# Expert rows of a mixture-of-experts layer: plain scatters to one line per (token, pick), and unsplit fp32 products

## The chip, the cores and the metric

One Trainium2 chip, and one of its cores. The metric is the device time of the program in microseconds (us), from the execution's start to its end. The kernel is one program; nothing runs on other cores.

## The reference, cut to what matters

4096 tokens of 256 values go through an attention to 64 context rows per sequence and then through a layer of 32 experts, of which each token picks 8. Both are added to their input.

```python
x = x + attention(layernorm(x), ctx, ctx)            # 64 sequences of 64 tokens, 32 heads of 8

def ffn(h):                                          # h = layernorm(x), T = 4096 rows of 256
    probs = softmax(h @ gate_w)                      # 32 experts
    w, sel = top_k(probs, 8);  w = w / sum(w)
    # per expert, in the order of the tokens, at most C = 2048 rows
    g = einsum('ech,ehi->eci', xg, w_gate)           # 256 -> 96
    u = einsum('ech,ehi->eci', xg, w_up)
    y = einsum('eci,eih->ech', silu(g) * u, w_down)  # 96 -> 256
    out = zeros(T + 1, 256).at[t_slot].add(w_slot * y)
    return out[:T]
x = x + ffn(layernorm(x))
```

## The kernel before

Everything is written by hand for the five engines, with semaphores. It has three stages.

**First stage, attention and routing.** A tile is 128 tokens (two sequences), and there are 32 tiles. The loop body is `frame`; each engine has its own, and the tiles overlap over up to six frames. SyncE (SP) issues the loads of x and the context, the expert weights w_gate and w_up of one expert per frame (into `stage`), and writes to DRAM: three lots of 128 x 256 zeros (L450) and the attention's result x1 (L454) go to four accumulators `acc`, 4096 + 128 rows each. ScalarE (ACT) casts the stage to `w_gu_hi` (L597) and VectorE (DVE) forms the remainder `w_gu_lo` (L900): each weight is kept as a sum of two fp32r numbers. For each tile DVE takes the eight largest logits, and from running counts an index `slot` into `table` for each pick. GpSimd (POOL) scatters the tile's normalized rows eight times into `table` (L524, an indirect DMA); a row carries 256 values, 32 expert weights and the token's number (289 words). Each expert has a region of its own in `table`, so its rows stand together.

**Middle.** DVE works out how many tiles of 128 rows each expert has and which expert tile n belongs to; the numbers go to rows of SBUF (L969 to L971), from where engines read them into registers. ACT loads w_down (L676) and casts it (L681), DVE forms the remainder (L980). SP and ACT write a block of pad rows behind each expert's last row (L476, L690). Pad rows point to the accumulators' rows from 4096 on.

**Second stage, expert products.** There are 288 tiles of 128 rows in 144 steps of two (`NS`), and each engine's `frame_b` is staggered: in frame s, PE transposes the rows of step s+1 (L1173, four transposes), multiplies step s by gate and up (L1185), step s-2 by down (L1200), and transposes step s-1's inner values (L1208). Gate and up have six products per tile, 128 rows deep and 192 columns wide: two halves of the 256 inputs, and for each hi x hi, hi x lo and lo x hi. Down has three per tile, 96 deep and 256 columns wide. ACT casts the transposed rows to hi (L698), applies silu (L704), copies y (L713) and casts the inner values' transposes (L718). DVE picks the row's expert weight (L991, L1001), forms the remainders (L1004, L1020), multiplies (L1013), and copies the token numbers to `targets` (L1029). POOL adds the 128 rows of y of each tile to `acc` by an indirect DMA with addition (L567), one `acc` after another in turn, and waits for an accumulator's earlier addition before the next to it. SP loads the rows of a step from `table` with two DMAs (L491) into one of four buffers, released by `x_turned` and `tokens_made`. Once in four steps PE and SP read the coming steps' numbers into registers (a load at the helper's line L128).

**Tail.** When every addition has landed, SP loads the four accumulators in 8 rounds of 4 x 512 KB (L505), DVE adds them with three additions of 128 x 1024 (L1037, L1038, L1043), and ACT stores each round's result (L727).

## Time and profile before

| | |
|---|---|
| time, median of 3 runs | 1081.08 us (1077.84 to 1083.36) |
| span of the profiled execution | 1076.7 us |
| PE / weight loads / DVE / ACT / POOL busy | 72% / 67% / 65% / 50% / 68% |
| moved by DMA | 183.5 MB, 170 GB/s in the mean |
| read from HBM / written | 80.7 MB / 102.0 MB |
| mean granted TensorE clock | 0.862 of full speed |

The profile's page gives shares of the whole span. The stages differ, so the rows below are read by stage: the first runs to about 441 us, when POOL has issued the last scatter to the table, the second starts near 470 us and ends at 1019 us, and the tail takes the rest. In rows of the timeline the first column is the start and the second the duration, and the brackets hold the idle time of the engine just before, with what ended it. PEld is the loading of weights into PE, which runs beside the products. SPq, ACTq and PEq are the queues that issue DMAs and register operations.

### The profile page before, as it was taken

The page shows a single profiled execution, that of the slowest core. Times are in us where ns is not written, and L with a number is a line of the kernel's source. Part 1 is how long each engine was busy: PE and PEld are TensorE (multiplying, and loading weights), DVE is VectorE, ACT ScalarE, POOL GpSimd, SP SyncE. Part 2 cuts the span into 40 slices and gives each one's busy share as a digit, 9 for nine tenths or more (in the row PEclk, how much of TensorE's full clock was granted, in tenths as well). Part 3 has the DMA queues.
Part 4 walks back from the last instruction along what each step waited for, and adds up shares of the span by engine and source line. Part 5 has one row for each costly group of instructions (what it writes and reads, how often), then busy time and mean ns, then how long its engine had stood idle before and what let it go on. Part 6 is the DMA issues. An engine that isn't in the chain of part 4 may idle for free.

```text
span 1076.7 us, 28521 instructions
## 1 busy us (share of the span) xinstructions
PE 773.1 (72%) x7182; PEld 719.0 (67%) x7183; DVE 699.0 (65%) x2461; ACT 541.4 (50%) x1195; POOL 728.3 (68%) x586
## 2 busy tenths in 40 slices
PE   5888887988798852059888787979788887978100
PEld 4787777877687741048787787869787877878100
DVE  4888888888878853336656565756566565665055
ACT  5876777677778720225444453535444453544000
POOL 0047777677767776308888888888888888888600
PEclk9988999799979975569989898999989898999555
DMA  3345666566556544969888888988888888887698
GB/s 102 106 153 182 192 193 204 168 193 202 194 174 194 193 145 127 253 157 161 150 148 157 144 154 141 164 141 158 150 150 155 146 153 146 159 149 118 94 407 337
DMA packets 168891, 183.52 MB, mean 170 GB/s; under 512 B 49264, under 2 KB 155504, under 8 KB 168816
## 3 DMA queue, kind: packets, MB, share of 16 engines
q0 software_dynamic: 53760, 75.66, 39.3%
q1 hardware_dynamic: 108400, 97.37, 30.7%
q10 hardware_dynamic: 6656, 9.71, 3.0%
q14 instruction: 56, 0.46, 0.2%
q8 instruction: 19, 0.31, 0.1%
HBM read 80.66 MB, written 102.01 MB: 170 GB/s over the span
## 4 chain that ended last, share of the span: by engine, by line
issue 17%; DMA 16%; PE 14%; POOL 8%; DVE 3%; SPq 2%; ACT 1%; POOLq 1%; DVEq 0%; ACTq 0%
DMA acc<-y,targets 12%; PE psum L1185 8%; POOL acc L567 5%; PE psum L1200 4%; DMA part<-acc 3%; POOL table L524 3%; PE psum L1173 2%; DVE x_t_lo L1004 1%; ACT y L713 1%; SPq L476 1%; PE psum L1208 1%; SPq L505 1%; DMA out<-part 1%; DMA table<-pad_row 1%; DVE weights L991 0%
## 5 line engine op out<-in xcount | busy, mean ns | idle before, releaser
L567 POOL DMA_INDIRECT acc<-y,targets x288 | 447.4, 1553 | 127.7 <-issue 67.1
L524 POOL DMA_INDIRECT table<-row,slot x256 | 255.1, 996 | 86.6 <-issue 83.0
L1185 PE MATMUL psum<-w_gu_hi,x_t_hi 128*128 x576 | 175.5, 305 | 64.9 <-DVE x_t_lo L1004 63.6
L1185 PEld LDWEIGHTS psum<-w_gu_hi,x_t_hi 128*128 128x128 f32 x576 | 117.1, 203 | 79.5 <-issue 78.4
L1185 PE MATMUL psum<-w_gu_lo,x_t_hi 128*128 x576 | 164.9, 286 | 0.0
L1185 PE MATMUL psum<-w_gu_hi,x_t_lo 128*128 x576 | 164.9, 286 | 0.0
L1173 PE MATMUL psum<-con,rows 128*128 128x128 f32 x576 | 92.7, 286 | 67.1 <-DMA rows<-table 46.5
L704 ACT ACTIVATE gated<-psum 128x192 f32<-128x192 f32 x144 | 47.7, 331 | 178.3 <-PE psum L1185 176.4
L713 ACT COPY y<-psum 128x512 f32<-128x512 f32 x144 | 84.4, 586 | 85.5 <-PE psum L1200 59.3
L1173 PEld LDWEIGHTS psum<-con,rows 128*128 128x128 f32 x576 | 70.0, 147 | 75.0 <-issue 70.8
L1185 PEld LDWEIGHTS psum<-w_gu_hi,x_t_lo 128*128 128x128 f32 x576 | 117.4, 204 | 0.0
L1185 PEld LDWEIGHTS psum<-w_gu_lo,x_t_hi 128*128 128x128 f32 x576 | 117.3, 204 | 0.0
L698 ACT CAST x_t_hi<-psum 128x512 fp32r<-128x512 f32 x144 | 85.2, 591 | 51.3 <-PE psum L1173 51.1
L1004 DVE TENSOR_TENSOR x_t_lo<-psum,x_t_hi 128x512 fp32r<-128x512 f32 x144 | 98.0, 681 | 1.9 <-ACT x_t_hi L698 1.7
L991 DVE SCALAR_TENSOR_TENSOR weights<-con,expert_of,rows 128x32 f32<-128x32 f32 x288 | 60.5, 249 | 59.5 <-issue 31.4
L1020 DVE TENSOR_TENSOR h_t_lo<-psum,h_t_hi 96x256 fp32r<-96x256 f32 x144 | 60.2, 418 | 52.2 <-ACT h_t_hi L718 51.7
L1064 PE MATMUL psum<-k_t,q_t 128*128 128x256 f32 x512 | 92.2, 332 | 0.0
L1200 PE MATMUL psum<-w_dn_hi,h_t_hi 96*128 x288 | 89.5, 311 | 3.2 <-DVE h_t_lo L1020 3.2
L1013 DVE SCALAR_TENSOR_TENSOR inner<-gated,weight,psum 128x96 f32<-128x96 f32 x288 | 76.4, 306 | 23.4 <-ACT gated L704 13.3
L1029 DVE COPY targets<-tokens 128x2 uint32 (+1 forms) x144 | 28.5, 198 | 96.4 <-DMA acc<-y,targets 69.8
L1075 PE MATMUL psum<-con,s_sub 128*128 128x128 f32 x512 | 80.8, 309 | 6.5 <-DVE s_sub L766 5.0
L1200 PE MATMUL psum<-w_dn_hi,h_t_lo 96*128 x288 | 84.4, 293 | 0.0
(118 smaller groups left out, 1761.3 us busy)
## 6 DMA issues: line engine op xcount, KB each, us to landing
rows<-table SPq DMA_DIRECT2D x288, 144.5 KB
part<-acc SPq DMA_DIRECT2D x32, 512.0 KB, 11.2
acc<-zeros SPq DMA_DIRECT2D x100, 128.0 KB
acc<-y,targets POOLq DMA_INDIRECT x288
x_q<-x SPq DMA_DIRECT2D x32, 128.0 KB
x_r<-x SPq DMA_DIRECT2D x32, 128.0 KB
acc<-x SPq DMA_DIRECT2D x32, 128.0 KB
table<-row,slot POOLq DMA_INDIRECT x256
```

The source lines that it names most:

```text
L524: pool.indirect_dma_start(out=table[:, :], out_offset=bass.IndirectOffsetOnAxis(ap=slot[u.r][:, k:k + 1], axis=0), in_=row[u.r][:, :], in_ ...
L567: pool.indirect_dma_start(out=acc[a][:, :], out_offset=bass.IndirectOffsetOnAxis(ap=targets[s.r][:, i:i + 1], axis=0), in_=y[s.r][:, i, :] ...
L698: act.copy(x_t[0][f.r % 2][:, :, :, :].rearrange("p i c t -> p (i c t)"), x_t_p[f.r % 2]).then_inc(x_hi, 1)
L713: act.copy(y[b.r][:, :, :].rearrange("p i e -> p (i e)"), y_p[b.r % 2]).then_inc(y_copied, 1)
L991: last = dve.scalar_tensor_tensor(out=weights[f.r % 2][:, i, :], in0=cc("number"), scalar=expert_of[:, bass.ds(f.n * 2 + i, 1)], in1=rows[ ...
L1004: dve.tensor_tensor(x_t[1][f.r % 2][:, :, :, :].rearrange("p i c t -> p (i c t)"), x_t_p[f.r % 2], x_t[0][f.r % 2][:, :, :, :].rearrange(" ...
L1013: last = dve.scalar_tensor_tensor(out=inner[s.r % 2][:, i, :], in0=gated[s.r % 2][:, i, :], scalar=weight[s.r % 2][:, i:i + 1], in1=gu_p[s ...
L1064: last = pe.matmul(scores_p[u][:, 2 * P * n:2 * P * (n + 1)], q_t[s.r][:, 2 * jp + gp, S * b:S * b + P], k_t[s.r][:, 2 * jp + b, :, :].rea ...
L1075: last = pe.transpose(scores_p[u][:, n * P:(n + 1) * P], flat[:, n * P:(n + 1) * P], ident)
L1173: last = pe.transpose(x_t_p[f.r % 2][:, (2 * i + c) * P:(2 * i + c + 1) * P], rows[f.r][:, i, c * P:(c + 1) * P], ident)
L1185: last = pe.matmul(gu_p[s.r % 2][:, 2 * I * i:2 * I * (i + 1)], x_t[xp][s.r % 2][:, i, c, :], w_gu[wp][:, c, bass.ds(at * (2 * I), 2 * I)] ...
L1200: last = pe.matmul(y_p[b.r % 2][:, i * E:(i + 1) * E], h_t[hp][b.r % 2][:, i, :], w_dn[wp][:, bass.ds(at * E, E)], start=(n == 0), stop=(n ...
```

## The change

The four accumulators give way to one array `parts` of 4096 x 8 rows: one line for each pick of each token. POOL writes the expert rows there with a plain indirect DMA instead of one that adds. The line is token x 8 + rank, and the rank is the number of this token's table keys that are larger than the row's own: a table row now carries the token's eight keys too (297 words instead of 289), and DVE counts them. Pad rows get a target past the end, which a bounds check drops. `parts` is zeroed in the first stage, 1 MB per tile in one DMA, since a pick beyond an expert's capacity has no row. x1 is kept in SBUF for all tiles and no longer written to DRAM.

The tail loads 32 tiles of 1 MB; DVE sums the eight lines of a token in three halvings, POOL adds x1, and ACT stores four tiles at a time.

All expert products take plain fp32 operands: two per tile for gate and up, one for down. The casts and the remainders, of weights and of transposed rows, are gone, with the buffer `stage`; w_gate and w_up are loaded straight to their place, and w_down at the start of the kernel instead of in the middle. The rings of `frame_b` are counted by eights, with the buffers' own numbers of 2 and 4 kept.

```diff
-ROW = E + NX + 1
+KEYS = E + NX
+ROW = KEYS + K + 1
...
-    acc = [nc.dram_tensor(f"acc{i}", (T + P, E), F32, kind="Internal").ap() for i in range(NACC)]
+    parts = nc.dram_tensor("parts", (T * K, E), F32, kind="Internal").ap()
...
-                if due(e.n - 1):
-                    sp.wait_ge(gu_lo, e.n - 1)
                 for m, w in enumerate((w_gate, w_up)):
-                    sp.dma_start(stage[e.r][:, :, I * m:I * (m + 1)],
+                    sp.dma_start(w_gu[:, :, bass.ds(e.n * (2 * I) + I * m, I)],
...
-                    for a in range(1, NACC):
-                        sp.dma_start(acc[a][bass.ds(t.n * P, P), :], zeros[:, :]).then_inc(zero_out, 16)
-                if t.at(-1).within(NT):
-                    u = t.at(-1)
-                    sp.wait_ge(x1_made, u.n + 1)
-                    sp.dma_start(acc[0][bass.ds(u.n * P, P), :], x1[u.r][:, :]).then_inc(x1_out[u.r], 16)
+                    sp.dma_start(parts[bass.ds(t.n * (P * K), P * K), :].rearrange("(p h k) e -> p h (k e)", p=P, k=2),
+                                 zeros[:, :].unsqueeze(1).broadcast_to([P, K // 2, 2 * E])).then_inc(zero_out, 16)
...
-            for a in range(NACC):
-                sp.dma_start(acc[a][T:T + P, :], zeros[:, :]).then_inc(zero_out, 16)
+            for g in range(NGRP):
+                wide = slice(WG * E * g, WG * E * (g + 1))
+                sp.dma_start(w_dn[:, wide].rearrange("i (e h) -> i e h", h=E),
+                             w_down[WG * g:WG * g + WG, :, :].rearrange("e i h -> i e h")).then_inc(weights_in, 16)
...
                 if due(s.n - 3):
                     sp.wait_ge(x_turned, s.n - 3)
-                if due(s.n - 3):
-                    sp.wait_ge(tokens_made, s.n - 3)
+                    sp.wait_ge(targets_made, s.n - 3)
...
+            for n in range(NT):
+                if n >= NPART:
+                    sp.wait_ge(totals, n - NPART + 1)
+                sp.dma_start(part[n % NPART][:, :], parts[n * P * K:(n + 1) * P * K, :].rearrange("(p k) e -> p (k e)", p=P)
+                             ).then_inc(part_in[n % NPART], 16)
...
-                    a = (2 * s.r + i) % NACC
-                    if due(16 * (s.q * 2 + s.r // 2)):
-                        pool.wait_ge(added[a], 16 * (s.q * 2 + s.r // 2))
-                    pool.indirect_dma_start(out=acc[a][:, :],
+                    pool.indirect_dma_start(out=parts[:, :],
                                             out_offset=bass.IndirectOffsetOnAxis(ap=targets[s.r][:, i:i + 1], axis=0),
-                                            in_=y[s.r][:, i, :], in_offset=None,
-                                            compute_op=ALU.add).then_inc(added[a], 16)
+                                            in_=y[s.slot(4)][:, i, :], in_offset=None, bounds_check=T * K - 1,
+                                            oob_is_err=False).then_inc(put[2 * s.slot(4) + i], 16)
...
+            for n in range(NT):
+                g = n // CR
+                pool.wait_ge(totals, n + 1)
+                if n % CR == 0 and g >= 2:
+                    pool.wait_ge(out_done[g % 2], 16 * (g // 2))
+                pool.tensor_tensor(done[g % 2][:, n % CR, :], total[n % 4][:, :], x1[:, n * E:(n + 1) * E],
+                                   ALU.add).then_inc(finished, 1)
...
+                    dve.tensor_tensor(higher[f.slot(2)][:, :, :], rows[f.slot(4)][:, :, KEYS:KEYS + K],
+                                      own_key[:, bass.ds(f.n * 2, 2)].unsqueeze(2).broadcast_to([P, 2, K]),
+                                      ALU.is_gt).then_inc(higher_made, 1)
...
+                    dve.tensor_reduce(rank[f.slot(2)][:, :], higher[f.slot(2)][:, :, :], AX.X,
+                                      ALU.add).then_inc(rank_made, 1)
...
+                    dve.tensor_tensor(targets[f.r][:, :], rank[f.slot(2)][:, :], rows[f.slot(4)][:, :, ROW - 1],
+                                      ALU.add).then_inc(targets_made, 1)
...
+            for n in range(NT + 2):
+                if n < NT:
+                    a = part[n % NPART]
+                    dve.wait_ge(part_in[n % NPART], 16 * (n // NPART + 1))
+                    dve.tensor_tensor(a[:, 0:4 * E], a[:, 0:4 * E], a[:, 4 * E:8 * E], ALU.add).then_inc(fours, 1)
...
-                        todo = [(c, xp, wp) for c in range(2) for xp, wp in ((0, 0), (0, 1), (1, 0))]
-                        for n, (c, xp, wp) in enumerate(todo):
-                            last = pe.matmul(gu_p[s.r % 2][:, 2 * I * i:2 * I * (i + 1)],
-                                             x_t[xp][s.r % 2][:, i, c, :],
-                                             w_gu[wp][:, c, bass.ds(at * (2 * I), 2 * I)],
-                                             start=(n == 0), stop=(n == len(todo) - 1))
+                        for c in range(2):
+                            last = pe.matmul(gu_p[s.slot(2)][:, 2 * I * i:2 * I * (i + 1)], x_t[s.slot(2)][:, i, c, :],
+                                             w_gu[:, c, bass.ds(at * (2 * I), 2 * I)], start=(c == 0), stop=(c == 1))
...
-                        todo = ((0, 0), (0, 1), (1, 0))
-                        for n, (hp, wp) in enumerate(todo):
-                            last = pe.matmul(y_p[b.r % 2][:, i * E:(i + 1) * E], h_t[hp][b.r % 2][:, i, :],
-                                             w_dn[wp][:, bass.ds(at * E, E)], start=(n == 0), stop=(n == 2))
+                        last = pe.matmul(y_p[b.slot(2)][:, i * E:(i + 1) * E], h_t[b.slot(2)][:, i, :],
+                                         w_dn[:, bass.ds(at * E, E)], start=True, stop=True)
```

## Rows read from the trace of the kernel before

**Rows 1.** Windows: stretch and length, busy us (instructions) by engine, granted clock, DMA share, GB/s.

```profile
200.00:300.00 100.00, 82.55 (x985) 74.98 (x984) 83.92 (x281) 74.98 (x162) 74.10 (x77) 0.91 0.60 189
...
700.00:800.00 100.00, 80.81 (x626) 76.53 (x624) 59.69 (x239) 44.29 (x105) 83.53 (x55) 0.93 0.87 149
...
1020.00:1076.00 56.00, 0.00 (x0) 0.00 (x0) 28.68 (x24) 0.00 (x0) 0.00 (x0) 0.50 0.94 374
```

**Rows 2.** Page, costliest groups: busy us, mean ns, idle before and what ended it.

```profile
L567 POOL DMA_INDIRECT acc<-y,targets x288 | 447.4, 1553 | 127.7 <-issue 67.1
L524 POOL DMA_INDIRECT table<-row,slot x256 | 255.1, 996 | 86.6 <-issue 83.0
```

**Rows 3.** Timeline of POOL at 703 us: start, duration, instruction, idle before.

```profile
702.93 1.55 POOL L567 DMA_INDIRECT acc<-y,targets  x1 [0.30 <-issue]
```

**Rows 4.** The line L567: durations in ns (least, median, most), first and last start.

```profile
L567 POOL DMA_INDIRECT acc<-y,targets x288: 1552/1552/1610, 481.7 to 1015.1; - x144
```

**Rows 5.** Timeline of PE, 477 to 485 us: where its parts begin.

```profile
477.82 0.34 PE L1185 MATMUL psum<-w_gu_hi,x_t_hi 128*128 x1
...
479.22 0.30 PE L1200 MATMUL psum<-w_dn_hi,h_t_hi 96*128 x1
...
479.97 0.38 PE L1208 MATMUL psum<-con,inner 128*96 128x128 f32 x2
...
480.19 0.60 PE L1173 MATMUL psum<-con,rows 128*128 128x128 f32 x4
480.54 0.34 PE L1185 MATMUL psum<-w_gu_hi,x_t_hi 128*128 x1
...
482.68 0.38 PE L1208 MATMUL psum<-con,inner 128*96 128x128 f32 x2
...
484.11 0.35 PE L1185 MATMUL psum<-w_gu_hi,x_t_hi 128*128 x1
```

**Rows 6.** Timeline of POOL: scatters to the table at 203 and at 432 us.

```profile
203.44 0.96 POOL L524 DMA_INDIRECT table<-row,slot  x1 [0.30 <-issue]
...
432.35 1.99 POOL L524 DMA_INDIRECT table<-row,slot  x1 [0.31 <-issue]
```

**Rows 7.** Timeline of PE in the middle: six unsplit fp32 products, clock at 0.50.

```profile
419.65 2.93 PE L1154 MATMUL psum<-con,values 128*128 128x128 f32 x12 [5.75 <-DVE pad_f L965]
```

**Rows 8.** The line L128, PE's sequencer: register loads, durations in ns.

```profile
L128 PEldq TENSOR_LOAD <-tile_experts x37: 846/988/1183, 469.0 to 996.4; - x37
```

**Rows 9.** Page, costliest groups: remainders on DVE.

```profile
L1004 DVE TENSOR_TENSOR x_t_lo<-psum,x_t_hi 128x512 fp32r<-128x512 f32 x144 | 98.0, 681 | 1.9 <-ACT x_t_hi L698 1.7
```

**Rows 10.** DMA queues at 700 to 800 us (first two), then 100 to 300 us.

```profile
q0 software_dynamic: 7751, 7.06, 58.3%
q1 hardware_dynamic: 7509, 7.72, 28.0%
...
q0 software_dynamic: 6533, 20.13, 29.0%
...
table<-row,slot POOLq DMA_INDIRECT x136
```

**Rows 11.** Timeline of PE: the first gate product.

```profile
471.68 0.52 PE L1185 MATMUL psum<-w_gu_hi,x_t_hi 128*128 x1
```

**Rows 12.** Timeline of the tail: SP's first loads, and DVE's sums of the last two rounds.

```profile
1018.97 8.35 SPq L505 DMA_DIRECT2D part<-acc  x16
...
1063.58 1.22 DVE L1037 TENSOR_TENSOR part<-part,part 128x1024 f32<-128x1024 f32 x1 [2.62 <-DMA part<-acc]
...
1069.87 1.22 DVE L1037 TENSOR_TENSOR part<-part,part 128x1024 f32<-128x1024 f32 x1 [2.60 <-DMA part<-acc]
```

**Rows 13.** The line L948: an addition-like operation of 128 x 512 on DVE.

```profile
L948 DVE TENSOR_TENSOR count_le<-count,con x1: 693/693/693, 415.3 to 415.3; 128x512 f32<-128x512 f32 x1
```

**Rows 14.** Waits, 100 to 380 us: who waited for whom, us, times, longest.

```profile
ACT row L627 <- DVE shift L891: 56.1, 24, 2.6
...
DVE logits L907 <- PE psum L1139: 34.8, 23, 2.3
```

More of the change, by code:

```diff
@@ L43 @@
 SCALE = float(D) ** -0.5
-NACC = 4
 VC = D + 1
@@ L94, in n, with slot, turn @@
         return self.q * self.ring + self.r
+    def slot(self, m):
+        return self.r % m
+    def turn(self, m):
+        return self.q * (self.ring // m) + self.r // m
     def within(self, count):
@@ L167, in build @@
         key_base = sb("key_base", [P, NX])
-        w_gu = [sb(f"w_gu_{x}", [P, 2, NX * 2 * I], F32R) for x in ("hi", "lo")]
+        w_gu = sb("w_gu", [P, 2, NX * 2 * I])
+        w_dn = sb("w_dn", [I, NX * E])
+        x1 = sb("x1", [P, NT * E])
+        zeros = sb("zeros", [P, 2 * E])
+        own_key = sb("own_key", [P, NCH * P])
         tile_rows = sb("tile_rows", [1, NCH * P], I32)
@@ L180, in build @@
         sb = allocate(phase_a)
-        stage = [sb(f"stage{i}", [P, 2, 2 * I]) for i in range(2)]
         x_q = [sb(f"x_q{i}", [P, E]) for i in range(2)]
@@ L227, in build @@
         pad_f = sb("pad_f", [P, NX])
-        x1 = [sb(f"x1_{i}", [P, E]) for i in range(2)]
         row = [sb(f"row{i}", [P, ROW]) for i in range(4)]
-        zeros = sb("zeros", [P, E])
         slot = [sb(f"slot{i}", [P, 8], U32) for i in range(4)]
@@ L246, in build @@
         weights = [sb(f"weights{i}", [P, 2, NX]) for i in range(2)]
-        tokens = sb("tokens", [P, 2 * NS], U32)
-        targets = [sb(f"targets{i}", [P, 2], U32) for i in range(4)]
+        higher = [sb(f"higher{i}", [P, 2, K]) for i in range(2)]
+        rank = [sb(f"rank{i}", [P, 2]) for i in range(2)]
+        targets = [sb(f"targets{i}", [P, 2], U32) for i in range(8)]
         phase_b.close()
@@ L251, in build @@
         sb = allocate(phase_c)
+        NPART = 8
         CR = 4
-        NPART = 4
-        part = [[sb(f"part{i}_{a}", [P, CR * E]) for a in range(NACC)] for i in range(NPART)]
+        part = [sb(f"part{i}", [P, K * E]) for i in range(NPART)]
+        total = [sb(f"total{i}", [P, E]) for i in range(4)]
+        done = [sb(f"done{i}", [P, CR, E]) for i in range(2)]
         phase_c.close()
@@ L469, in _ @@
                 sp.wait_ge(sent[k], 16 * K * (NT // 4))
-            for k in range(2):
-                sp.wait_ge(x1_out[k], 16 * (NT // 2))
-            sp.wait_ge(tiles_known, 4)
             with sp.Fori(0, NX // 16) as e:
@@ L592, in frame @@
                     act.activation(ex[:, :], logits[:, :], ACT.Exp, bias=neg_top[:, 0:1]).then_inc(ex_made, 1)
-                if t.within(NX):
-                    act.wait_ge(stage_in[t.r], 32 * (t.q + 1))
-                    settle(act, turns)
-                    act.copy(w_gu[0][:, :, bass.ds(t.n * (2 * I), 2 * I)], stage[t.r][:, :, :]).then_inc(gu_hi, 1)
                 if front.within(NT):
@@ L626, in frame @@
                         act.wait_ge(sent[k.r], 16 * K * k.q)
-                    act.activation(row[k.r][:, 0:E], x1[rear.r][:, :], ACT.Identity, bias=shift[:, 0:1],
+                    settle(act, turns)
+                    act.activation(row[k.r][:, 0:E], x1[:, bass.ds(rear.n * E, E)], ACT.Identity, bias=shift[:, 0:1],
                                    scale=rstd[:, 0:1]).then_inc(row_normed, 1)
@@ L710, in frame_b @@
                     for i in range(2):
-                        if due(16 * (b.q * 2 + b.r // 2 - 1)):
-                            act.wait_ge(added[(2 * b.r + i) % NACC], 16 * (b.q * 2 + b.r // 2 - 1))
-                    act.copy(y[b.r][:, :, :].rearrange("p i e -> p (i e)"), y_p[b.r % 2]).then_inc(y_copied, 1)
+                        if due(16 * b.turn(4)):
+                            act.wait_ge(put[2 * b.slot(4) + i], 16 * b.turn(4))
+                    act.copy(y[b.slot(4)][:, :, :].rearrange("p i e -> p (i e)"), y_p[b.slot(2)]).then_inc(y_copied, 1)
                 if h.within(NS):
@@ L912, in frame @@
                         dve.wait_ge(sent[k.r], 16 * K * k.q)
[L913 to L914 removed]
+                    dve.tensor_scalar(row[k.r][:, ROW - 1:ROW], row[k.r][:, ROW - 1:ROW],
+                                      float(4 * P * K), None, ALU.add).then_inc(row_named, 1)
                 if front.within(NT):
@@ L1031, in _ @@
-            run_frames(dve, frame_b, 4, -1, 4, NS - 12, NS, unroll=16)
-            for n in range(T // P // CR):
-                a = part[n % NPART]
-                dve.wait_ge(part_in[n % NPART], 16 * NACC * (n // NPART + 1))
-                dve.tensor_tensor(a[0][:, :], a[0][:, :], a[1][:, :], ALU.add).then_inc(half_sum[0], 1)
-                dve.tensor_tensor(a[2][:, :], a[2][:, :], a[3][:, :], ALU.add).then_inc(half_sum[1], 1)
-                if due(n + 1):
-                    dve.wait_ge(half_sum[0], n + 1)
-                if due(n + 1):
-                    dve.wait_ge(half_sum[1], n + 1)
-                dve.tensor_tensor(a[0][:, :], a[0][:, :], a[2][:, :], ALU.add).then_inc(summed, 1)
+                if f.within(NS):
+                    dve.wait_ge(rank_made, f.n + 1)
+                    for i in range(2):
+                        if due(16 * (f.turn(4) - 1)):
+                            dve.wait_ge(put[2 * f.slot(4) + i], 16 * (f.turn(4) - 1))
+                    dve.tensor_tensor(targets[f.r][:, :], rank[f.slot(2)][:, :], rows[f.slot(4)][:, :, ROW - 1],
+                                      ALU.add).then_inc(targets_made, 1)
```

232 lines of the change are left out of this document (96 added, 136 removed).

## The prediction

> **What bounds the kernel now.** I read the windows first, to split the span by stage, then the costliest groups, and then short stretches of the timeline of the engine that is never idle.
>
> The windows [rows 1] show three stages. In attention and routing (to about 441 us) DVE and PE are busy over 80%. In the expert products (about 470 to 1017 us) POOL is busy exactly 83.5 us of every 100, PE 81 and DVE 60, and this sameness is the mark of the bound. In the tail nearly only DMA works, at 374 GB/s with its ends included. The groups [rows 2] name POOL's work: 288 scatter-adds of 1553 ns against 256 plain scatters of the first stage with 996 ns. The timeline of POOL [rows 3] shows a scatter-add of 1.55 us behind 0.30 us of issue, and the next starts 1.86 us later: 3.71 us for a step of two row tiles, 144 x 3.71 = 535 us. POOL issues them from 481.7 to 1015.1 us [rows 4]: 533 us, so this is what sets the stage. PE comes next: where POOL does not hold it, its step takes 2.72 us (first gate product at 477.82, the next at 480.54) [rows 5].
>
> **The scatters.** A scatter without addition is costed by the plain one of the first stage: 0.96 us and 0.30 us of issue, 1.27 us from one to the next [rows 6], so 2.53 us per step. No row shows one with a bounds check, or one to 1 KB lines. Its price lies between 0.96 us (or a little below, since the row here is shorter) and the 1.55 us of the add form. I take 0.96, because the table's scatter differs least: same 128 rows per instruction, same indices from SBUF, no addition. POOL would then want 144 x 2.53 = 364 us and no longer sets the pace.
>
> **What is late next: PE.** The step at 477.82 gives its parts [rows 5]: twelve gate and up products from 477.82 to 479.22, six down products to 479.97, two transposes of 0.11 each to 480.19, then four transposes to 480.54. An unsplit fp32 product is two passes: 6 products at L1154 show 12 instructions in 2.93 us [rows 7]. One of those takes about (2.93 - 0.42) / 11 = 0.228 us for 128 columns while the clock is at 1.2 GHz, which is 2.1 cycles per column. Since a weight load goes with each, that row bounds the streaming from above only; from below it is the 0.11 to 0.12 us from one product of L1185 to the next at 2.4 GHz (twelve in 1.40 us) [rows 5]. Scaled at 2.1 cycles to 2.4 GHz, a pass of 192 columns takes 0.17 us and one of 256 columns 0.23. Gate and up: 8 passes, 0.16 to 0.17 each, 1.33 us (before 1.40). Down: 4 passes, 0.22 each, 0.89 us (before 0.75). The step becomes 2.72 - 0.07 + 0.14 = 2.79, and I take 2.85 since the bound from above is nearer to a plain reading of the row. The ends: 0.83 us less if passes stay at 0.11 (12 x 0.11 = 1.32 in place of the 2.15 they took until now; the step is then 1.9 us and POOL's 2.53 decides), and 3.0 at 0.18 and 0.25.
>
> Every fourth step PE's sequencer reads the expert numbers from SBUF, 0.99 us [rows 8]. In the trace this isn't hidden: after the transposes at 482.68 the next gate product starts at 484.11, 1.43 us later, where the step before had 0.57 (479.97 to 480.54): 0.86 us lost [rows 5]. Unsplit, PE gets half as many products for the same time, so its sequencer can be further ahead: I take 0.5 us of the 0.86, that is 0.13 per step, with 0 and 0.25 as ends. Step: 2.85 + 0.13 = 2.98 us, call it 3.0.
>
> The rest of a step fits beside it. ACT keeps its four operations (0.59, 0.33, 0.59, 0.37: 1.9 us). DVE loses the two subtractions of 0.68 and 0.42 us [rows 9] and the copies of tokens, and gets one comparison, one reduction of 16 values and one addition, each near the 0.22 us of small operations: about 1.7 us. DMA: a load of rows took 28.0% of 16 engines x 100 us over 53 issues, 8.5 engine-us, and a scatter-add 17.0; a plain scatter of the first stage took 29.0% x 16 x 200 / 136 = 6.8 [rows 10]. A step then wants 2 x (8.5 + 6.8) = 31 engine-us, 1.9 us on 16 engines. The load of rows is now released by the targets, at the end of DVE's step rather than its middle; four buffers leave it about three steps, 9 us, ahead of PE.
>
> Start of the stage: first product at 471.68 [rows 11]. I take 1.5 us off, for the middle (below): 470.2. PE runs 146 steps to the last down product: 146 x 2.98 = 435, so 905. Then the copy of y (0.6), two scatters (2.5) and the landing (in the trace 1018.97, when the tail begins, less 1015.1 + 1.56: 2.3 [rows 4, 12]): 911 us, against 1018.97 now: 108 us earlier.
>
> **The tail.** Now 8 rounds load 16.8 MB and write 4.2 MB; from round to round it takes 6.29 us (1063.58 to 1069.87) [rows 12], for 2.62 MB, 417 GB/s. DMA sets this pace, since DVE's three sums take 3.7 of the 6.29. Afterwards 33.6 MB come in and 4.2 MB go out: 37.7 MB / 417 = 90.5 us. The fixed part is what the tail has today beyond its bytes: 1018.97 to the end at 1076.7 is 57.7, less 21.0 MB / 417 = 50.3, so 7.4 us; with one more sum and POOL's addition at the very end, 8. Tail 98.5, 41 us more than today. Below, DVE's three sums per tile are 1.22 for 1024 columns, 0.69 for 512 and 0.41 for 256 [rows 12, 13], 2.3 us beside 90.5 / 32 = 2.83 of DMA. POOL's addition of 128 x 256 has no row; from below it is as fast as DVE's 0.41, from above three times that. Either end is hidden, except once at the end.
>
> DVE and POOL both read SBUF here. The Trainium skill, SBUF — State Buffer, section "SBUF: two separate sides", says that a DVE operation with two SBUF inputs and a GpSimd operation that reads SBUF exclude each other for a whole instruction. By that the two would go in turn, 2.3 + 0.4 to 1.2 us per tile, and the tail would be up to 32 x 0.7 = 22 us longer. No row of the trace shows such a pair, so it is an end of the tail's cost that I keep out of the sum. DMA: Bandwidth & Descriptors, section "Where 436 GB/s comes from", of the Trainium skill puts the HBM side at about 358 GB/s, by which the tail's bytes would take 105 us; this trace has 417 over the same kind of loads, and I go by the trace.
>
> **The first stage.** DVE's subtraction L900 and ACT's copy L597 (some 0.55 us each) go, once per tile. DVE's next operation is the copy of the logits, for which it waits for PE 34.8 us in 23 tiles, 1.5 each [rows 14]: that wait absorbs L900. ACT waits 56.1 us for the shift, 2.3 a tile. So nothing is gained, at most 0.7 us a tile (the step is 11.8 us there, POOL's eight scatters and the power want 11.1), 20 us as an end (136 scatters in 200 us are 17 tiles [rows 10]; eight of 1.27 us and a power of 0.74 with its issue are 11.1). Against it stand the zeros, 1 MB per tile in one DMA where four of 128 KB were: 0.5 MB more, 1.3 us of DMA at 417 GB/s per 11.8 us, where the queues are 60% busy [rows 1]; and w_down, 3.1 MB, ahead of the first loads at 13 us, some 8 us of DMA of which the prefetch by three tiles covers most. I take 0, with -10 and +12. In the middle, w_down is no longer loaded between 424 and 444 us; POOL's scatter of 1.99 us at 432.35 [rows 6] and two more lose their excess, 2 us; pads and rows are 297 words instead of 289, +0.6. Sum -1.5. The extra line of own_key (0.5 us on DVE) falls into POOL's last scatters.
>
> **Sum.** 1076.7 - 108 + 41 = 1009.7 us of span (the -1.5 is within the 108). The median of the runs is 1081.1, 4.4 above the profiled span; with this added, 1014. For the rivals the same 4.4 is added.
>
> **Rivals.**
> 1. POOL sets the pace (PE's passes are cheaper than I read, near 0.11 us): 144 x 2.53 = 364 and 10 us of lead, then 98.5: about 470 + 374 + 4 + 98.5 + 4.4 = 951 us. For it: the products at L1154 are hidden by weight loads of nearly the same length. Against: 192 and 256 columns are streamed twice. 0.13.
> 2. PE is dearer: 3.2 to 3.4 us per step, from a clock of 0.93 as now between 600 and 800 us [rows 1], or from the number loads not hidden. 1045 to 1075 us. 0.15.
> 3. The plain scatter of results costs POOL as much as the add form (bounds check, 1 KB lines): the stage stays at 535 us and the longer tail comes on top, 1076.7 - 1.5 + 41 + 4.4 = 1121. This is the slower side; it decides from (41 - 1.5) / 144 = 0.27 us saved per step, that is if a scatter takes over 1.42 us. Against it: the first stage's 0.96. 0.08.
> 4. The tail goes slower (an exclusion of DVE and POOL, or the 1 KB lines of the output): +10 to +22, 1025 to 1036. 0.08, within the range.
>
> **How the numbers follow.** The forecast (990 to 1035) has 0.56, the rivals 0.13, 0.15, 0.08 and 0.08. Range 950 to 1065: it leaves out rival 3 and the far ends of 1 and 2. Faster by over 0.5% (about what a measurement tells from no change): 0.90; slower by over 0.5%: 0.08; within: 0.02.
>
> **What would show it.** The scatter of results at 0.96 us with POOL idle before it on ACT's y; PE busy near 95% with a step of 3.0 us; passes of L1185's successor 0.16 to 0.17 us apart; the tail 98 us at some 415 GB/s; the first stage ending within 10 us of 445. Wrong if the scatter is over 1.4 us, if PE waits for rows, or if the first stage stretches with the zeros.

## The result, and the profile after

The kernel after takes 1014.49 us in the median of four runs (1011.45 to 1020.26), the kernel before, beside it on the same chip, 1082.22. The ratio is 0.9367, with the 95% interval [0.9329, 0.9404]. The profiled execution spans 1018.4 us where that of before spans 1076.7. In both kernels a time is some 1.9 us above its span, so this profile is of the slowest of the four runs. In some executions of a kernel the granted clock is lower throughout and the time longer; the profile of the kernel without zeros, below, is of such a one (1027.84 us, mean clock 0.824), and its median is that of its other three runs.

Windows of the kernel after (stretch and length, busy us (instructions) of PE, PEld, DVE, ACT and POOL, granted clock, DMA share, GB/s):

```profile
200.00:300.00 100.00, 80.36 (x948) 72.84 (x946) 80.27 (x283) 69.65 (x149) 71.10 (x74) 0.91 0.71 236
...
700.00:800.00 100.00, 98.61 (x621) 91.15 (x620) 45.01 (x277) 58.03 (x137) 67.98 (x69) 1.00 0.61 187
800.00:900.00 100.00, 99.38 (x630) 92.50 (x630) 45.43 (x280) 58.74 (x140) 68.28 (x71) 1.00 0.62 188
...
920.00:1018.00 98.00, 0.00 (x0) 0.00 (x0) 83.14 (x96) 0.00 (x0) 44.02 (x32) 0.50 0.92 378
```

In the expert products the bound has moved. POOL's even 83.5 us of every 100 [rows 1] is now 68, and PE is busy 98.6 to 99.4. The share of DMA there fell from 0.87 to 0.61, though it moves more (187 for 149 GB/s): an addition in DRAM cost the DMA engines more than its bytes.

The page's groups of the kernel after show the scatters, PE's products, and where DVE waits:

```profile
L556 POOL DMA_INDIRECT parts<-y,targets x288 | 284.1, 986 | 170.3 <-issue 107.3
L518 POOL DMA_INDIRECT table<-row,slot x256 | 252.2, 985 | 88.9 <-issue 85.6
L1158 PE MATMUL psum<-w_gu,x_t 128*128 x1152 | 212.2, 327 | 0.0
L987 DVE SCALAR_TENSOR_TENSOR inner<-gated,weight,psum 128x96 f32<-128x96 f32 x288 | 77.6, 311 | 189.2 <-ACT gated L687 189.1
```

L556 answers to L567 of [rows 2]: 986 ns where the add form took 1553. It has a bounds check and 1 KB lines, and its mean is that of L518 in the same kernel, without the check (985 ns); by the medians (986 ns and, below, 963) the check and the lines cost 0.02 us at most. L987 shows how much slack DVE has now: it waits 189 us for ACT, which waits for PE.

The lines by source, for the ends of the stages (least, median and most duration in ns, first and last start):

```profile
L518 POOL DMA_INDIRECT table<-row,slot x256: 959/963/1239, 72.3 to 460.1; - x128
...
L1158 PE MATMUL psum<-w_gu,x_t x1152: 326/326/528, 492.9 to 905.1; 128*128 x192
...
L498 SPq DMA_DIRECT2D part<-parts x32: 327/328/713, 916.7 to 991.9; - x32
```

So the profiled spans divide like this, in us:

| part | before | after | forecast |
|---|---|---|---|
| start to the first gate product | 471.7 | 492.9 | 470.2 |
| to the tail's first load | 547.3 | 423.8 | 440.8 |
| tail | 57.7 | 101.7 | 98.5 |
| span | 1076.7 | 1018.4 | 1009.7 |

The total came out near the forecast, but its parts did not all: the first part is 22.7 us over, the second 17.0 under, the third 3.2 over.

PE's timeline in the kernel after, at 600 us (start, duration, instruction, idle before):

```profile
600.44 1.47 PE L1158 MATMUL psum<-w_gu,x_t 128*128 x8
601.74 1.03 PE L1168 MATMUL psum<-w_dn,h_t 96*128 x4
602.61 0.39 PE L1176 MATMUL psum<-con,inner 128*96 128x128 f32 x2
602.83 0.60 PE L1147 MATMUL psum<-con,rows 128*128 128x128 f32 x4
603.26 1.47 PE L1158 MATMUL psum<-w_gu,x_t 128*128 x8
604.57 1.03 PE L1168 MATMUL psum<-w_dn,h_t 96*128 x4
605.43 0.39 PE L1176 MATMUL psum<-con,inner 128*96 128x128 f32 x2
606.25 0.66 PE L1147 MATMUL psum<-con,rows 128*128 128x128 f32 x4 [0.43 <-issue]
```

A step is 603.26 - 600.44 = 2.82 us. Eight gate and up passes take 1.30 us, 0.163 each, and four down passes 0.87, 0.217 each. At 2.4 GHz, the granted 1.00 of this stretch, that is 2.0 cycles for each of the 192 and 256 columns. A product is two such passes, four cycles per column. The Trainium skill, FP8 and Floating Point Precision, section "TensorE Precision Notes", counts four passes through the array for true fp32; the trace agrees with four in the sum, shown as two instructions of double length.

The last row shows the one stall: the four transposes start 0.82 us after the two before them, where one step earlier it was 0.22. That is 0.6 us, and it comes at the turn of the loop, once in 16 steps. From 500 to 900 us the four windows hold 628 + 620 + 621 + 630 = 2499 products; at 18 per step these are 138.8 steps, of 2.88 us each.

### The profile page after: what moved, and what is told of

Its sections match the earlier page's. It is cut to its first block, busy times and chain, and to the rows that moved or that the text cites. A ratio compares the mean times of both kernels' runs of the same rounds, so it can differ in the third digit from the quotient of the medians.

```text
span 1018.4 us, 25234 instructions
## 1 busy us (share of the span) xinstructions
PE 767.9 (75%) x6318; PEld 706.2 (69%) x6319; DVE 592.3 (58%) x2350; ACT 519.6 (51%) x1155; POOL 606.3 (60%) x618
## 3 DMA queue, kind: packets, MB, share of 16 engines
q0 software_dynamic: 26112, 72.53, 19.7%
## 4 chain that ended last, share of the span: by engine, by line
PE 38%; DMA 7%; issue 4%; DVE 4%; POOL 3%; ACTq 1%; SPq 0%; ACT 0%; DVEq 0%; POOLq 0%
PE psum L1158 18%; PE psum L1168 11%; PE psum L1147 6%; DMA part<-parts 5%; PE psum L1176 3%; POOL table L518 2%; DVE part L1010 1%; DVE part L1006 1%; ACTq L673 1%; DMA table<-pad_row 1%; DVE total L1016 0%; DVE inner L987 0%; DMA rows<-table 0%; DMA table<-row,slot 0%; ACTq L136 0%
## 5 line engine op out<-in xcount | busy, mean ns | idle before, releaser
L556 POOL DMA_INDIRECT parts<-y,targets x288 | 284.1, 986 | 170.3 <-issue 107.3
L518 POOL DMA_INDIRECT table<-row,slot x256 | 252.2, 985 | 88.9 <-issue 85.6
L1158 PE MATMUL psum<-w_gu,x_t 128*128 x1152 | 212.2, 327 | 0.0
L987 DVE SCALAR_TENSOR_TENSOR inner<-gated,weight,psum 128x96 f32<-128x96 f32 x288 | 77.6, 311 | 189.2 <-ACT gated L687 189.1
L1158 PEld LDWEIGHTS psum<-w_gu,x_t 128*128 128x128 f32 x1152 | 184.4, 191 | 0.5 <-issue 0.2
L1168 PE MATMUL psum<-w_dn,h_t 96*128 x576 | 148.8, 380 | 1.9 <-ACT h_t L700 1.9
L695 ACT COPY y<-psum 128x512 f32<-128x512 f32 x144 | 84.5, 587 | 84.0 <-PE psum L1168 83.5
L681 ACT COPY x_t<-psum 128x512 f32<-128x512 f32 x144 | 85.2, 591 | 61.7 <-PE psum L1147 61.1
L1168 PEld LDWEIGHTS psum<-w_dn,h_t 96*128 96x128 f32 x576 | 105.4, 190 | 10.3 <-issue 2.4
L1037 PE MATMUL psum<-k_t,q_t 128*128 128x256 f32 x512 | 97.7, 346 | 0.0
L1062 PE MATMUL psum<-v_t,probs 128*64 128x18 f32 x2048 | 83.7, 227 | 2.5 <-ACT probs L584 2.4
L1037 PEld LDWEIGHTS psum<-k_t,q_t 128*128 128x128 f32 x512 | 84.8, 244 | 0.1
L740 DVE TENSOR_REDUCE s_max<-psum 128x16 f32<-128x1024 f32 x64 | 78.1, 1220 | 8.4 <-PE psum L1037 7.0
L747 DVE TENSOR_TENSOR s_sub<-psum,s_max 128x1024 f32<-128x1024 f32 x64 | 78.4, 1224 | 1.1
```

Of the source, the lines that this page charges most:

```text
L518: pool.indirect_dma_start(out=table[:, :], out_offset=bass.IndirectOffsetOnAxis(ap=slot[u.r][:, k:k + 1], axis=0), in_=row[u.r][:, :], in_ ...
L556: pool.indirect_dma_start(out=parts[:, :], out_offset=bass.IndirectOffsetOnAxis(ap=targets[s.r][:, i:i + 1], axis=0), in_=y[s.slot(4)][:, ...
L681: act.copy(x_t[f.slot(2)][:, :, :, :].rearrange("p i c t -> p (i c t)"), x_t_p[f.slot(2)]).then_inc(x_copied, 1)
L695: act.copy(y[b.slot(4)][:, :, :].rearrange("p i e -> p (i e)"), y_p[b.slot(2)]).then_inc(y_copied, 1)
L740: dve.tensor_reduce(s_max[u][:, :], scores_p[u].rearrange("p (x t) -> p x t", t=S), AX.X, ALU.max).then_inc(max_made[u], 1)
L747: dve.tensor_tensor(s_sub[u][:, :, :], scores_p[u].rearrange("p (x t) -> p x t", t=S), s_max[u][:, :].unsqueeze(2).broadcast_to([P, 16, S] ...
```

## Experiments

Each run stands beside runs of the kernel before on its own chip, with medians of 1083.73, 1089.58 and 1085.65 us in the three groups of runs. A time without an interval is a single one.

**The addition alone, put back.**

```diff
-                                            oob_is_err=False).then_inc(put[2 * s.slot(4) + i], 16)
+                                            oob_is_err=False, compute_op=ALU.add).then_inc(put[2 * s.slot(4) + i], 16)
```

> The changed kernel with the addition put back into the scatter of results, and nothing else; the lines are zeroed, so the sums are the same. Theory (the form of the scatter is the gain): the instruction goes from 0.99 to about 1.55 us, a step from 2.9 to 3.7 us, the stage grows by 144 x 0.8 = 115 us, and the time is some 1130 us, above the kernel before by about 50, the longer tail and first stage being paid for nothing. Rival (the unsplit products are the gain): the time stays near 1015 us.

Measured: 1133.55 us. The line L556 of this kernel, by source:

```profile
L556 POOL DMA_INDIRECT parts<-y,targets x288: 1552/1552/1613, 495.4 to 1028.7; - x144
```

One argument of one call makes the scatter 1552 ns again and the stage 545.7 us (485.7 to 1031.4), as before. It is worth 119 us here, and without it the change loses 50 us to the kernel before: the tail's price with nothing to pay for it. The expectation was met. Rival 3, had it come, would have been 1133 us and not 1121.

**The addition alone, taken out of the kernel before.**

```diff
-                                            in_=y[s.r][:, i, :], in_offset=None,
-                                            compute_op=ALU.add).then_inc(added[a], 16)
+                                            in_=y[s.r][:, i, :], in_offset=None).then_inc(added[a], 16)
```

> The kernel before with the addition taken out of its scatters (so the sum over picks is left out: the last expert row stands in each line), products still split in hi and lo. Theory: POOL's step falls to 2.5 us and PE's split step of 2.72 us with its register loads decides at 2.9 to 3.0; the stage from first gate product to last landing falls from 547 to about 435 us and the time to some 970 us. Rival (unsplit products matter as much): PE with split products holds the step at 3.2 us or more, over 1000 us.

Measured: 990.43 us, between the two expectations; neither holds. Windows of this kernel:

```profile
600.00:700.00 100.00, 91.61 (x777) 88.32 (x777) 72.51 (x294) 55.19 (x131) 62.33 (x66) 1.00 0.60 182
```

And its waits from 600 to 700 us (who waited for whom, us, times, longest):

```profile
PE psum L1172 <- issue: 3.0, 4, 1.0
PE psum L1184 <- DVE x_t_lo L1003: 2.8, 2, 1.5
PE psum L1172 <- DVE x_t_lo L1003: 2.3, 5, 0.5
```

PE makes a step in 2.75 us where nothing holds it. In the windows from 600 to 800 us it makes 777 + 767 products, 24 per step, which is one step in 3.11 us. So the split products are 0.07 us shorter per step, and yet the step in the mean is 0.23 us longer than the 2.88 of the kernel after. PE stands 8.1 us of these 100; 5.1 of them it waits for a remainder of DVE's (`x_t_lo`), an operation that unsplit products do not need, and for 3.0 the profile names no cause. The stage takes 453.7 us (477.1 to 930.8) against 423.8. So the rest of the change brings this stage some 30 us, which the prediction did not count. Most of it fits the unsplit products, but that is argued: the two kernels also differ in how targets are made and how POOL waits, and no run changes the products alone.

**w_down loaded late**, by ACT's queue in the middle, as the kernel before has it.

```diff
-            for g in range(NGRP):
-                wide = slice(WG * E * g, WG * E * (g + 1))
-                sp.dma_start(w_dn[:, wide].rearrange("i (e h) -> i e h", h=E),
...
             run_frames(act, frame, 4, -2, 3, 27, NT + 2)
 
+            act.wait_ge(routed, 2)
+            for g in range(NGRP):
+                wide = slice(WG * E * g, WG * E * (g + 1))
+                act.dma_start(w_dn[:, wide].rearrange("i (e h) -> i e h", h=E),
```

> The changed kernel with w_down loaded in the middle, by ACT's queue after the routing, as the kernel before did, unsplit. Theory W (the 3.1 MB ahead of the first loads cost the first stage 8 to 14 us of its 21): the first eight tiles come 8 to 14 us earlier, 2 to 3 us are given back at POOL's last scatters: 1004 to 1009 us. Rival Z (the zeros of 1 MB per tile cost it): within 3 us of 1014.

**The zeros left out** (the output of a pick beyond an expert's capacity is then undefined).

```diff
-                    sp.dma_start(parts[bass.ds(t.n * (P * K), P * K), :].rearrange("(p h k) e -> p h (k e)", p=P, k=2),
-                                 zeros[:, :].unsqueeze(1).broadcast_to([P, K // 2, 2 * E])).then_inc(zero_out, 16)
...
-            pool.wait_ge(zero_out, 16 * NT)
```

> The changed kernel without the zeroing of the 4096 x 8 lines (left out: the zeros that picks beyond an expert's capacity need). Theory W: the first stage stays 12 us or more above the kernel before, about 1006 us. Rival Z (zeros contend with the loads): the first stage returns to within 8 us of the kernel before's 441 us and the time falls by 13 to 20 us, 994 to 1001 us. Third (neither: the first stage is longer by its order of work or PE's clock): both this and the late w_down within 4 us of 1014.

Measured: 1017.53 us, 0.9407 [0.9367, 0.9446], with w_down late; 1017.19 us, 0.9378 [0.9336, 0.9419], without the zeros. Neither is faster than the change: theory W and rival Z both fail, and the third expectation, within 4 us of 1014, holds. A window of the kernel without zeros:

```profile
200.00:300.00 100.00, 87.27 (x879) 80.61 (x878) 74.42 (x255) 65.53 (x137) 66.56 (x70) 0.76 0.45 136
```

The DMA share fell from 0.71 to 0.45 and the tiles came no sooner. A step from tile to tile, read off the timeline between two starts of DVE's RECIPROCAL of `inv` (one for each tile, from 60 to 400 us), shows it better than the end of the stage, which the clock moves too. In the kernel before, the fourth shortest of its steps is 11.36 us, in the kernel after 11.75, with w_down late 11.69 and without zeros 11.77. Two such steps, the first of the kernel before (11.36 us):

```profile
268.20 0.35 DVE L792 RECIPROCAL inv<-psum 128x32 f32<-128x32 f32 x1
...
279.56 0.35 DVE L792 RECIPROCAL inv<-psum 128x32 f32<-128x32 f32 x1
```

the second of the kernel after (11.76):

```profile
224.27 0.35 DVE L773 RECIPROCAL inv<-psum 128x32 f32<-128x32 f32 x1
...
236.03 0.35 DVE L773 RECIPROCAL inv<-psum 128x32 f32<-128x32 f32 x1
```

Both costs that I had priced were traffic, and neither makes the step. In the first three tiles w_down may do something: the third RECIPROCAL comes 9.4 us later in the kernel after than before, and 1.4 with w_down late; but only 2.2 in the run with DVE's tail below, which also loads w_down at the start.

**x1 made and read at a fixed address.** What the change also did to the first stage is keep x1 whole in SBUF. Each engine that touches a tile's part then computes its address in a register, at that point of its chain. Here DVE writes x1 to one of two buffers at fixed addresses, DVE and ACT read it there, and SP copies it to the whole x1 by a DMA.

```diff
+                if t.at(-1).within(NT):
+                    u = t.at(-1)
+                    sp.wait_ge(x1_made, u.n + 1)
+                    sp.dma_start(x1[:, bass.ds(u.n * E, E)], x1_r[u.r][:, :]).then_inc(x1_out[u.r], 16)
...
-                    settle(act, turns)
-                    act.activation(row[k.r][:, 0:E], x1[:, bass.ds(rear.n * E, E)], ACT.Identity
+                    act.activation(row[k.r][:, 0:E], x1_r[rear.r][:, :], ACT.Identity
...
-                    dve.tensor_tensor(x1[:, bass.ds(rear.n * E, E)], att[:, :], x_r[k][:, :],
+                    dve.tensor_tensor(x1_r[k][:, :], att[:, :], x_r[k][:, :],
...
-                    settle(dve, turns)
-                    dve.bn_stats(stats[:, 0, :], x1[:, bass.ds(rear.n * E, E)]).then_inc(stats2, 1)
+                    dve.bn_stats(stats[:, 0, :], x1_r[rear.r][:, :]).then_inc(stats2, 1)
```

> The changed kernel with x1 in two buffers at fixed addresses, as the kernel before had it, and a copy by SP's queue from there to the whole x1 in SBUF. Theory S (x1 at a register's address, with a register operation behind each wait, lengthens DVE's and ACT's chain by 0.3 to 0.4 us per tile, and PE's longer pause lowers its clock more often): the tile returns from 11.75 to 11.4 us at full clock, the last scatter to the table from 460 to 440 to 447 us, 996 to 1005 us. Rival C (only the clock's turns, which differ from run to run): the shortest tile stays at 11.7 us, 1011 us or more.

Measured: 1004.90 us (1003.50 to 1008.63), 0.9248 [0.9186, 0.9310], 9.6 us less than the change in its medians; the intervals of the two ratios do not overlap, and the expectation of theory S is met. The scatters to the table and a window of this kernel:

```profile
L524 POOL DMA_INDIRECT table<-row,slot x256: 956/960/1314, 68.5 to 442.8; - x128
...
200.00:300.00 100.00, 83.33 (x984) 75.77 (x982) 80.97 (x279) 71.59 (x153) 72.42 (x76) 0.90 0.76 249
```

POOL's last scatter to the table is at 442.8 us, near the 440.4 of the kernel before, with more traffic than ever (249 GB/s). The fourth shortest step is 11.29 us. Where the time had gone is seen in one chain of one tile. Timeline of the kernel before, 270 to 273 us:

```profile
269.68 0.41 DVE L835 TENSOR_TENSOR x<-att,x_r 128x256 f32<-128x256 f32 x1
...
270.12 0.43 DVE L846 BATCH_NORM_STATS2 stats<-x 128x6 f32<-128x256 f32 x1
...
271.63 0.66 PE L1120 MATMUL psum<-ident_r,k_parts 128*128 128x128 f32 x4 [1.25 <-DVE k_parts L773]
...
272.63 0.15 DVE L891 SCALAR_TENSOR_TENSOR shift<-mean_var,rstd 128x2 f32<-128x2 f32 x1
...
272.89 0.60 ACT L627 ACTIVATE row<-x,shift,rstd 128x256 f32<-128x256 f32 x1 [2.40 <-DVE shift L891]
```

The same place in the kernel after, 226 to 230 us:

```profile
225.85 0.41 DVE L812 TENSOR_TENSOR x<-att,x_r 128x256 f32 x1
...
226.44 0.43 DVE L825 BATCH_NORM_STATS2 stats<-x 128x6 f32 x1
...
227.94 0.66 PE L1093 MATMUL psum<-ident_r,k_parts 128*128 128x128 f32 x4 [1.49 <-DVE k_parts L754]
...
228.94 0.15 DVE L871 SCALAR_TENSOR_TENSOR shift<-mean_var,rstd 128x2 f32<-128x2 f32 x1
...
229.35 0.60 ACT L621 ACTIVATE row<-x,shift,rstd 128x256 f32 x1 [2.79 <-DVE shift L871]
```

And with x1 at a fixed address again (x_r stands for the two buffers), 227 to 231 us:

```profile
227.09 0.41 DVE L823 TENSOR_TENSOR x_r<-att,x_r 128x256 f32<-128x256 f32 x1
...
227.53 0.43 DVE L835 BATCH_NORM_STATS2 stats<-x_r 128x6 f32<-128x256 f32 x1
...
230.04 0.15 DVE L881 SCALAR_TENSOR_TENSOR shift<-mean_var,rstd 128x2 f32<-128x2 f32 x1
...
230.31 0.60 ACT L628 ACTIVATE row<-x_r,shift,rstd 128x256 f32<-128x256 f32 x1 [2.41 <-DVE shift L881]
```

From x1 to its statistics DVE needs 0.59 us where it needed 0.44, and from the shift to ACT's row it is 0.41 instead of 0.26: 0.15 us twice in this tile, each while the next engine waits. At fixed addresses both are back, 0.44 and 0.27. Over all 32 tiles the medians go from 0.44 to 0.58 and from 0.19 to 0.41, 0.36 us together, and those of the experiment are 0.44 and 0.19. PE's pause before the transposes of k grows from 1.25 to 1.49.

All kernels of this study, by where x1 is kept (the last on the left and the last three on the right are described below; steps from 60 to 400 us, and each column in the order of its kernels):

| | whole, register address | two buffers, fixed address |
|---|---|---|
| kernels | after, addition back, w_down late, no zeros, tail by DVE | before, before without addition, fixed, all three, two of them, larger loads |
| fourth shortest step | 11.75, 11.74, 11.69, 11.77, 11.73 | 11.36, 11.35, 11.29, 11.38, 11.36, 11.37 |
| median step | 12.1, 12.1, 12.1, 12.7, 12.0 | 11.5, 11.7, 11.6, 11.8, 11.7, 11.7 |
| steps over 13 us, of 25 to 28 | 5, 4, 8, 12, 3 | 1, 2, 2, 6, 1, 1 |
| first gate product | 492.9, 485.7, 490.6, 501.3, 484.5 | 471.7, 477.1, 477.1, 485.0, 475.4, 471.6 |

The fourth shortest steps fall into two sets with nothing between them, whatever else was changed, and so do the medians. The first gate products (medians 490.6 and 476.2) follow, with more spread: 484.5 on the left is below 485.0 on the right.

**The tail: x1 added by DVE** instead of by POOL.

```diff
+                    dve.tensor_tensor(done[g % 2][:, m % CR, :], total[m % 4][:, :], x1[:, m * E:(m + 1) * E],
+                                      ALU.add).then_inc(finished, 1)
...
-                pool.tensor_tensor(done[g % 2][:, n % CR, :], total[n % 4][:, :], x1[:, n * E:(n + 1) * E],
-                                   ALU.add).then_inc(finished, 1)
```

> The changed kernel with x1 added by DVE in the tail instead of POOL. Theory (DVE and POOL exclude each other there, a tile of 2.6 us of DVE beside 2.83 of DMA): DVE's sum of 512 columns returns from 1.21 to 0.68 us and a tile takes DVE 2.5 to 2.7 us, so DMA stays the bound: tail shorter by 2 to 4 us, by the last tiles and by POOL's bunching after each store, 1010 to 1013 us. Rival (the exclusion costs the tail 10 us or more): 1004 us or less. Third (DVE's fourth sum costs as much as the exclusion): within 2 us of 1014.

Measured: 1014.26 us (1008.50 to 1016.73), 0.9330 [0.9269, 0.9391]: in the medians nothing that can be told, in the profile a tail of 98.1 us (908.6 to 1006.7) for 101.7. The difference is in every profile: the five kernels with POOL in the tail have one of 100.3 to 102.1 us, the four without 97.9 to 98.1. Timeline of the kernel after in its tail, 928 to 933 us:

```profile
928.81 0.72 POOL L568 TENSOR_TENSOR done<-total,x 128x256 f32<-128x256 f32 x1 [13.32 <-DVE total L1016]
...
931.54 1.23 DVE L1006 TENSOR_TENSOR part<-part 128x1024 f32<-128x1024 f32 x1
931.63 1.71 POOL L568 TENSOR_TENSOR done<-total,x 128x256 f32<-128x256 f32 x1 [2.10 <-DVE total L1016]
932.68 1.21 DVE L1010 TENSOR_TENSOR part<-part 128x512 f32<-128x512 f32 x1
```

And the sums when DVE makes all of them, in the groups of the experiment:

```profile
L1003 DVE TENSOR_TENSOR part<-part 128x512 f32<-128x512 f32 x32 | 21.9, 683 | 0.0
...
L1016 DVE TENSOR_TENSOR done<-total,x 128x256 f32<-128x256 f32 x32 | 13.3, 418 | 6.5 <-DMA out<-done 6.5
```

Alone, POOL's addition takes 0.72 us. Begun beside a sum of DVE it takes 1.71, and DVE's next sum 1.21 instead of 0.68: each waits for the other to finish. The Trainium skill, SBUF — State Buffer, section "SBUF: two separate sides", says just this, and the trace agrees. But it is hidden, and does not make the 3.6 us. DVE's three sums in the groups of the kernel after,

```profile
L1006 DVE TENSOR_TENSOR part<-part 128x1024 f32<-128x1024 f32 x32 | 41.1, 1283 | 21.1 <-DMA part<-parts 20.6
L1010 DVE TENSOR_TENSOR part<-part 128x512 f32<-128x512 f32 x32 | 33.4, 1044 | 0.0
L1016 DVE TENSOR_TENSOR total<-part 128x256 f32<-128x256 f32 x32 | 14.7, 463 | 0.0
```

come to 1.28 + 1.04 + 0.46 = 2.79 us a tile with the waiting, about what DMA wants: from the first sum of 1024 columns to the last it is 84.5 us in the kernel after and 84.8 in the experiment. The difference lies behind the last store. The line L155 is the end of the program, L501 is SP's wait for that store; first the kernel after, then POOL in the experiment:

```profile
L501 SPq EVENT_SEMAPHORE  x1: 17/17/17, 1014.9 to 1014.9; - x1
L155 POOLq DRAIN  x1: 7522/7522/7522, 1010.7 to 1010.7; - x1
...
L155 POOLq DRAIN  x1: 8967/8967/8967, 904.7 to 904.7; - x1
```

In the kernel after the last store has landed at 1014.9, 98.2 us into the tail, but POOL drains for 7.5 us from its last additions on, to 1018.2, and the program ends only then. In the experiment POOL is done with its scatters and drains at 904.7, beside the tail, and the store lands at 1006.2, 97.7 us into it and 0.5 before the end. So the exclusion and the additions cost some 0.5 us, against the 22 that I had as an end, and the other 3.1 are POOL's drain. The expectation's 2 to 4 us came true by a mechanism that it did not name. Why the drain takes so long stays open; POOL had one in the kernel before too, of 9.9 us from 1012.0 on, beside the tail.

**All three** (fixed address, w_down late, tail by DVE), and **two of them** (w_down at the start as in the change).

```diff
...
             dve.wait_ge(routed, 2)
+            for k in range(2):
+                dve.wait_ge(x1_out[k], 16 * (NT // 2))
...
```

These lines alone are new, a wait for the copies of x1 ahead of the expert products; the rest are the edits above.

> Three changes to the changed kernel together: x1 in two buffers with a copy, w_down loaded in the middle, and x1 added by DVE. Theory S and W and the exclusion: 990 to 1000 us, with the first stage ending near 441 us. If only the clock's turns set the first stage: 1008 us or more.

> The changed kernel with x1 in two buffers at fixed addresses and a copy, and x1 added by DVE in the tail; w_down stays at the start. If the two add up (10 us by the addresses, 3.6 us by the tail): 999 to 1003 us. If the tail's part is hidden by its DMA: 1004 to 1006 us.

Measured: 1002.84 us, 0.9211 [0.9152, 0.9270], for three, 3 us above what was expected; 997.79 us (993.75 to 1001.13), 0.9185 [0.9140, 0.9230], for two, 1 us below. The second is the fastest of all that compute the whole result, 16.7 us below the change. The intervals of the two overlap, so nothing speaks for a late w_down.

**Half as many loads of expert numbers on PE**, each larger, on top of the fastest version.

```diff
-                if s.slot(4) == 0:
+                if s.r == 0:
                     expert_at[:] = load_values(nc, mybir.EngineType.PE,
-                                               tile_experts[0:1, bass.ds(s.n * 2, 12)], NX - 1)
+                                               tile_experts[0:1, bass.ds(s.n * 2, 20)], NX - 1)
...
```

> The same, and PE reads the expert numbers once in 8 steps of the expert products instead of once in 4. Theory L (what a step takes over 2.82 us is the register load, 0.3 to 0.7 us each time): 18 loads less, 5 to 12 us less than the kernel with the two changes. Rival (a load takes as much longer as it brings more values, or the excess is something else): within 3 us of it.

Measured: 1007.04 us (1001.66 to 1013.57), 0.9285 [0.9225, 0.9346]: slower, each of its four runs above all four of the version that it is built on; theory L fails. Waits from 500 to 850 us (who waited for whom, us, times, longest), first of the version it is built on:

```profile
PEld psum L1160 <- issue: 5.0, 7, 0.9
```

then with the larger loads:

```profile
PEld psum L1160 <- issue: 12.8, 15, 1.2
```

In these 350 us, some 122 steps, seven stalls became fifteen, once in eight steps for once in 16, each longer, and the step went from 2.86 to 2.93 us. A load of 12 numbers, 0.95 us, hides behind the queued products three times in four; one of 20, 1.52 us, never does.

## Why the prediction was right in the total, and where it missed

- **The bound and the scatters.** POOL set the pace, and a plain scatter costs 0.986 us where 0.96 was taken; the check and the 1 KB lines cost at most the difference. Both experiments on the addition confirm the mechanism, at 119 and 93 us. Right.
- **PE is late next.** 2.82 us where 2.85 was read from [rows 5, 7], with passes of 0.163 and 0.217 for 0.17 and 0.22. Right, and rival 1 is out: a pass takes two cycles per column. Rival 2 is out too, with neither a lower clock nor loads in full.
- **Register loads.** 0.13 us per step was taken; all that a step has over 2.82 us is 0.06 (2.88 - 2.82), and the stall shown, 0.6 us once in 16 steps, is 0.04 of it. It falls at the turn of the loop, and no run tells the turn from the load there. Of the guess that PE's sequencer runs further ahead, the direction was right and the size short: three of four loads are hidden whole. These 0.07 us a step, the 0.03 of the step itself and the last two steps, which have no gate products and are shorter, are the 17.0 us.
- **The first stage, the step that failed.** "I take 0, with -10 and +12": the profile shows +19.7 to the last scatter and +1.5 in the middle, outside the range of the term. The two costs named were transfers, and they are hidden. The one that was there, x1 at a register's address, was in the diff and had no term: 0.36 us in two links of the tile's chain, 11.36 to 11.75 us a tile, some 12 us over the stage, and 9.6 us in the medians. x1 was moved into a larger buffer, and with it came the computation of its address on two engines, which the prediction passed over. DVE's wait for the logits did take up the removed L900, as said: it went from 34.8 us [rows 14] to 45.6.
- **What stays open there.** The other 7 us or so of the first stage in this profile fit tiles that ran at a lower granted clock (steps over 13 us: 1 of 28 before, 5 of 27 after), and a later start. Such steps are more frequent where x1 is whole (3 to 12 in a profile) than where it is in two buffers (1 to 6), as theory S said of the clock, but the two ranges overlap, there is one profile of each kernel, and no run separates what turns the clock. Nor was it tried which of the two, the address or the pause that lets the register settle, makes the two delays, nor x1 kept whole in the kernel before.
- **The tail.** 98.5 forecast, 101.7 measured, of which 98.2 to the landing of the last store. The sum of bytes over the DMA rate was right, and the exclusion, held out of it for want of a row, is hidden; rival 4 is out. The 3.2 us too much come from POOL's drain at the end of the program. It was hidden in the kernel before, where POOL's work ended with the scatters, and the addition of x1 on POOL brought it to the end; the prediction had no term for it.
- **The total.** +22.7 - 17.0 + 3.2 = +8.9 us by parts, +8.7 in the spans (the forecast's parts are rounded). The medians are closer, 1014.49 against 1014, because the profile after is of its slowest run and that of before of one of its faster ones. Missed terms of opposite sign cancelled, which is luck; the agreement says less than it seems.

## What to carry to other kernels

Replace an addition in DRAM by plain scatters to separate lines when the queue that issues it sets the pace, and price the sum at the end as bytes over the DMA rate: here 119 us against 44. Then read the diff again for what it does to addresses: a buffer that was one of two and becomes an array over all tiles puts a register computation between an engine's wait and its work, and on a chain that several engines pass that is paid in every tile; a small ring with a copy by DMA was free. Look also at which engine works last: one small operation of POOL at the end of the tail made the program wait 3.1 us for POOL's drain, and on DVE it did not. Two errors of opposite sign can make a total look right, so compare the stages.

## What the runs showed that was not expected

- The addition in an indirect DMA costs its issuing engine 0.57 us more for 128 rows (1553 against 986 ns), and the 16 DMA engines as well: q0 fell from 58.3% of their time over 100 us [rows 10] to 22.7% for more bytes.
- Loads and stores together moved 422 GB/s between 940 and 1000 us of the kernel after. The Trainium skill, DMA: Bandwidth & Descriptors, section "Where 436 GB/s comes from", puts the HBM side at about 358; the trace disagrees, and the forecast of the tail that went by 417 was the nearer (98.2 us to the last landing).
- The granted clock was 1.00 in all four windows from 500 to 900 us of the kernel after, where it had been 0.93 from 700 to 800 us [rows 1].
- Fewer and larger register loads on PE were dearer than more and smaller ones: 2.93 against 2.86 us a step.
